# Second layer's taps, scales and sign thresholds made in the turning stage, their constants loaded during the mix

## The chip, the cores and the metric

The kernel runs on one core of a Trainium2 chip. The metric is the device time of one execution in microseconds (us). The kernel before took 2152.1 us, the median of three runs from 2143.68 to 2156.0 us.

## The reference

Two layers work on `x`, an array of 16 images x 32 channels x 256 x 256 numbers. The first normalizes `x` by groups of channels, takes 64 x 64 modes of a Hartley transform, mixes the channels with a weight for each mode and transforms back. The second normalizes again, takes signs, convolves 3 x 3 with the signs of a weight, scales, shifts, clips at zero and adds the result.

```
x = x + _L0_conv_ref(_gn(x), L0_conv_weight, L0_conv_bias)
...
xb = _binarize_act(x)          # sign of the group-normalized x
wb = _binarize_weight(weight)  # +1 or -1
out = lax.conv_general_dilated(xb, wb, ...)
inv = gamma / jnp.sqrt(running_var + EPS)
out = out * inv + (beta - running_mean * inv)
x = x + jax.nn.relu(out)
```

Only the sign of the normalized `x` is used, so the second group norm needs just a threshold for each image and channel. It follows from the means of `x` and the first layer's bias.

## The kernel before

Five stages follow one another, each in a block of its own, and no engine starts a block before all have left the one before it: weights, the forward transform, the mix of channels, the turning of the spectrum (the second block of `mix_stage`, from 1028 us), and `inverse_stage` (from 1110.7 us to the end), which transforms back and does all of the second layer.

**Turning stage.** For each of the 16 images b, TensorE (PE) multiplies 68 times (`put`, L750) into PSUM buffer `v_ps[b % 2]`, ScalarE (ACT) writes the high half of the result into `zf` (L792), VectorE (DVE) the low half (L772, L774, counted by `z_lo`), and SyncE (SP) stores `zf` to `zfreq` in HBM. PE begins image b only when DVE has finished image b - 2 (`pe.wait_ge(z_lo, 3 * (b - 1))`). The stage ends when the last store has landed.

**Inverse stage.** An image has 8 chunks (`CHUNKS`) of 32 rows, 128 chunks in all. They run through a software pipeline (`run`): a chunk's inverse transform (`over_w`, L1143), the sum with `x` in the tile `y` (`add_x`, L1032), sign (L1084), the two copies of sign rows in `split` (by a DMA from SP, L892, and by DVE, L1047), convolution (`conv`, L1171), scale and clip (L1090), second sum (`finish`, L1039), store (L1096). SP's queue holds, in this order for each step, the copy of sign rows of the chunk before, which waits for its sign, and the load of `x` three chunks ahead.

Before the first chunk, the transform over the height is made for the whole first image and for one part of the second: nine times `over_h` on PE (L1129), high half on ACT (`z_high`, L1076), low half on DVE (`z_low`, L979). Three PSUM tiles take turns, so the fourth `over_h` waits for the first `z_low`. DVE does the second layer's set-up among this: `set_taps` (L986 to L996: 36 small copies into `taps`) stands ahead of the first `z_low`, `set_cuts` (L1003 to L1011) behind the second. `set_taps` waits for four constants that SP loads between the parts of `z_raw` (L919 to L922), `set_cuts` for a power on GpSimd (POOL, L954) and a product on PE (L1188).

Of the kernel before, what the change touches and what calls it, by code (L numbers as in the profile page):

```python
# [28 lines left out]
F32 = mybir.dt.float32  # L29
F16 = mybir.dt.float16  # L30
BF16 = mybir.dt.bfloat16
ALU = mybir.AluOpType
# [22 lines left out]
ROOT2 = (1393, 985)  # L55

# [503 lines left out]
def mix_stage(nc, w_16, w_in, load_weights, w_row0, spec, zfreq, consts):  # L560
# [5 lines left out]
    with ExitStack() as outer:  # L566
# [4 lines left out]
        eyes_in = outer.enter_context(nc.semaphore("eyes_in"))  # L571
        with ExitStack() as ctx:
# [8 lines left out]
            with nc.Block() as block:  # L581
                @block.sync
                def _(sp):
                    def load_spectrum(ch, i):
                        for q in range(4):
                            for role, ri in ((0, 1), (1, 0)):
                                sp.dma_start(s_16[q:128:4, i, role, :, :, :].rearrange("c b a v -> c b (a v)"),
                                             spec[ri, :, :, QS[q], bass.ds(4 * ch + 1, 4), :].rearrange("c b a v -> c b (a v)")).then_inc(s_in[i], 16)

                    load_spectrum(0, 0)  # L590
                    load_spectrum(1, 1)
                    for e, of in enumerate(("c_eye16", "c_eye_minus", "c_eye_rest")):
# [112 lines left out]
        with ExitStack() as ctx:  # L705
# [4 lines left out]
            turned = sem("rows_turned")  # L710
# [19 lines left out]
            with nc.Block() as block:  # L730
# [10 lines left out]
                def _(pe):  # L741
                    pe.wait_ge(eyes_in, 48)
# [18 lines left out]

                @block.vector
                def _(dve):
                    def image(j, i, first):
# [33 lines left out]
def inverse_stage(nc, x, zfreq, out, w1, columns, consts, mean_x, out_scale):  # L798
# [4 lines left out]
    with ExitStack() as ctx:  # L803
# [15 lines left out]
        conv_w = sb("conv_w", [128, C, 9])  # L819
        conv_b = sb("conv_b", [128, C, 9], BF16)  # L820
        taps = sb("taps", [128, 4, 3, C], BF16)
        cols = sb("cols", [128, 5])
        inv = sb("inv", [128, 1])
        root = sb("root", [128, 1])
        half_r = sb("half_r", [128, 1])
        nothing = sb("nothing", [128, 32], F16)
        tmp = sb("tmp", [128, 1])
        shift = sb("bn_shift", [128, 1])
        of_group = sb("of_group", [128, G])
        pair = sb("pair", [128, 128])  # L830
        by_group = sb("by_group", [128, NB, G])
        mean_c = sb("mean_c", [128, NB])
        bias_dev = sb("bias_dev", [128, 1])
        cut = sb("cut", [128, NB])
# [6 lines left out]
        consts_in, setup, taps_set, bias_avg, cut_set = sem("inv_consts_in"), sem("setup"), sem("taps_set"), sem("bias_avg"), sem("cut_set")  # L841
        rooted, dft_consts_in = sem("bn_rooted"), sem("dft_consts_in")
# [29 lines left out]
        with nc.Block() as block:  # L872
            @block.sync
            def _(sp):
# [57 lines left out]
            def _(pool):  # L932
# [18 lines left out]
                nc.gpsimd.memset(nothing[:, :], 0.0).then_inc(rooted, 1)  # L951
                pool.wait_ge(rooted, 1)
                pool.wait_ge(setup, 6)
                nc.gpsimd.tensor_tensor(root[:, :], tmp[:, :], half_r[:, :], ALU.pow).then_inc(rooted, 1)  # L954
                pool.wait_ge(rooted, 2)
# [4 lines left out]
            def _(dve):  # L960
                n = [0]

                def in_turn(ins):

                    ins.then_inc(setup, 1)
                    n[0] += 1
                    dve.wait_ge(setup, n[0])

                in_turn(nc.vector.memset(half_r[:, :], -0.5))
                for rows_at in (whole, split):  # L970
                    for column in (0, W + 1):
                        in_turn(nc.vector.memset(rows_at[:, :, column:column + 1], 0.0))
# [10 lines left out]
                def set_taps():  # L983

                    dve.wait_ge(consts_in, 16 * 4)
                    in_turn(nc.vector.tensor_scalar(tmp[:, :], cols[:, 4:5], EPS_BN, None, ALU.add))  # L986
                    in_turn(nc.vector.memset(taps[:, :, :, :], 0.0))

                    in_turn(nc.vector.tensor_scalar(conv_b[:, :, :], conv_w[:, :, :], 0.0, 2.0, ALU.is_ge, ALU.mult))
                    in_turn(nc.vector.tensor_scalar(conv_b[:, :, :], conv_b[:, :, :], -1.0, None, ALU.add))  # L990
                    for r_out, held in enumerate(((0, 1, -2, -1), (0, 1, 2, 3), (0, 1, 2, 3), (4, 5, 2, 3))):
                        for r, row in enumerate(held):
                            lanes, ky = slice(32 * r, 32 * r + 32), row - r_out + 1
                            if 0 <= ky <= 2:
                                for kx in range(3):
                                    ins = nc.vector.tensor_copy(taps[lanes, r_out, kx, :], conv_b[lanes, :, 3 * ky + kx])  # L996
                    in_turn(ins)
                    dve.sem_inc(taps_set, 1)

                def set_cuts():  # L1000

                    dve.wait_ge(rooted, 2)
                    in_turn(nc.vector.tensor_tensor(inv[:, :], cols[:, 1:2], root[:, :], ALU.mult))  # L1003
                    in_turn(nc.vector.tensor_tensor(tmp[:, :], cols[:, 3:4], inv[:, :], ALU.mult))
                    in_turn(nc.vector.tensor_tensor(shift[:, :], cols[:, 2:3], tmp[:, :], ALU.subtract))

                    in_turn(nc.vector.tensor_tensor(by_group[:, :, :], mean_x[:, :, :], of_group[:, :].unsqueeze(1).to_broadcast((128, NB, G)), ALU.mult))
                    in_turn(nc.vector.tensor_reduce(out=mean_c[:, :], in_=by_group[:, :, :], axis=AX.X, op=ALU.add))
                    dve.wait_ge(bias_avg, 1)
                    in_turn(nc.vector.tensor_tensor(bias_dev[:, :], cols[:, 0:1], w_ps[0][:, 0, 0:1], ALU.subtract))  # L1010
                    in_turn(nc.vector.tensor_scalar(cut[:, :], mean_c[:, :], -1.0, bias_dev[:, :], ALU.mult, ALU.add))  # L1011
                    dve.sem_inc(cut_set, 1)

# [21 lines left out]
                def finish(j, i, k, q):  # L1035
# [3 lines left out]
                    nc.vector.scalar_tensor_tensor(out=s, in0=act_out[:, q, :, :], scalar=cols[:, 0:1], in1=s,  # L1039
# [9 lines left out]
                def step(at, there):  # L1049
                    if there(0):  # L1050
                        j, i, k = at(0)
                        if k == 0:
                            nc.vector.tensor_copy(cut_now[:, i:i + 1], cut[:, bass.ds(2 * j + i, 1)])
# [16 lines left out]
            def _(act):  # L1070
# [15 lines left out]
                def relu(j, i, k, q, first):  # L1086
                    act.wait_ge(conv_done, QC * chunks_before(j, i, k) + q + 1)
                    if not first:
                        act.wait_ge(o_done, QC * chunks_before(j, i, k) + q - 1)
                    nc.scalar.activation(act_out[:, q, :, :], c_ps[q][:, :, :], ACT.Relu,  # L1090
                                         bias=shift[:, :], scale=inv[:, :]).then_inc(relu_done, 1)
# [21 lines left out]
                act.wait_ge(cut_set, 1)  # L1113
# [3 lines left out]
            def _(pe):  # L1117
# [29 lines left out]
                def conv(j, i, k, q, first):  # L1147
# [10 lines left out]
                    for two in range(2):  # L1158
# [7 lines left out]
                        for part in range(max(map(len, parts))):  # L1166
                            for kx in range(3):
                                for r in (1, 2, 0, 3):
                                    if part < len(parts[r]):
                                        to, m, lanes, tile, b = parts[r][part]  # L1170
                                        ins = nc.tensor.matmul(c_ps[q][32 * r:32 * r + 32, to:to + m, :], taps[lanes, r, kx, :],  # L1171
# [15 lines left out]
                pe.wait_ge(consts_in, 16 * 4)  # L1187
                nc.tensor.matmul(w_ps[0][:, 0, 0:1], pair[:, :], cols[:, 0:1], start=True, stop=True).then_inc(bias_avg, 1)  # L1188
# [4 lines left out]
                pe.wait_ge(taps_set, 1)  # L1193
                pe.wait_ge(cut_set, 1)
# [11 lines left out]
def build(nc, x, w0, w1, columns, out, consts):  # L1206
# [5 lines left out]
    with ExitStack() as ctx:  # L1212
# [3 lines left out]
        w_in = [ctx.enter_context(nc.semaphore(f"rows_in{i}")) for i in range(2)]  # L1216
        with nc.sbuf_tensor("w_piece", [128, W_PLACES, 2, 4 * M * C * C // 128], F16) as w_piece:
            weight_stage(nc, w0, w_pairs, w_row0, consts, out_scale, w_piece, w_stored)
            with nc.sbuf_tensor("x_or_w", [128, C * 512], F32) as x_or_w:
# [15 lines left out]
                mix_stage(nc, w_16, w_in, load_weights, w_row0, spec, zfreq, consts)  # L1235
        inverse_stage(nc, x, zfreq, out, w1, columns, consts, mean_x, out_scale)
# [16 lines left out]
```

## Time and profile before

| | |
|---|---|
| runs | 2143.68, 2152.1, 2156.0 us |
| the profiled execution's own time | 2149.74 us |
| its span in the profile | 2146.9 us |
| mean granted TensorE clock | 0.846 of full speed |
| busy share of the span: PE, DVE, ACT, POOL | 69%, 80%, 60%, 35% |

The span lacks 2.84 us that lie around it. The shares are averages over stages with different limits, so the change is to be read from the stretch about 1028 to 1150 us, in which all that it moves stands.

### The profile page before, as it was taken

What the parts mean: (1) busy time and instruction counts of PE and PEld (TensorE: products, weight loads), DVE (VectorE), ACT (ScalarE), POOL (GpSimd) and SP (SyncE); (2) the same over time, 40 slices, a digit from 0 to 9 for tenths busy, and PEclk for the clock granted to TensorE, in tenths of its full rate; (3) what the DMA queues carried; (4) which work ended last, traced back from release to release, by engine and by line L of the source; (5) the groups of instructions that cost most, each with busy time, mean ns of one, the idle gap of its engine ahead of it and who ended that gap; (6) DMA issues with size and microseconds to landing.
All of it is one profiled execution on the core that took longest, in us unless ns stands there. A gap on an engine that the chain in (4) does not pass through costs nothing. (4 is left out here: it accounts for less than half of the span.)

```text
span 2146.9 us, 63345 instructions
## 1 busy us (share of the span) xinstructions
PE 1473.8 (69%) x25430; PEld 1064.2 (50%) x25430; DVE 1724.6 (80%) x2817; ACT 1298.7 (60%) x1187; POOL 743.5 (35%) x308
## 2 busy tenths in 40 slices
PE   0046766767657674444967888788888888888886
PEld 0046665666656664444964444444444444444443
DVE  7699988989889992211348999899898989989886
ACT  1577867878688882111225676566666656667665
POOL 0068877888778882000011110111210112121000
PEclk9987777777678877555888999899899999989998
DMA  7976656656565647777248999999999999999999
GB/s 314 354 253 207 219 189 208 201 190 216 196 209 190 221 161 245 240 258 240 83 144 186 312 311 322 302 310 317 295 330 291 320 306 303 320 293 325 311 324 290
DMA packets 193971, 552.99 MB, mean 258 GB/s; under 512 B 34720, under 2 KB 69664, under 8 KB 157856
## 3 DMA queue, kind: packets, MB, share of 16 engines
q1 hardware_dynamic: 164000, 405.61, 60.6%
q10 hardware_dynamic: 29696, 143.31, 19.3%
q8 instruction: 223, 3.65, 0.7%
q14 instruction: 52, 0.43, 0.1%
HBM read 346.56 MB, written 168.96 MB: 240 GB/s over the span
## 5 line engine op out<-in xcount | busy, mean ns | idle before, releaser
L430 POOL TENSOR_TENSOR g_lo<-x_or_w,g_hi 128x2048 f16<-128x2048 f32 x128 | 519.6, 4081 | 0.7 <-DVE g_hi L371 0.6
L1171 PE MATMUL c_ps<-whole,taps 128*32 128x512 bf16 x3120 | 418.2, 399 | 95.6 <-DMA split<-whole 86.5
L1171 PE MATMUL c_ps<-split,taps 128*32 128x512 bf16 (+2 forms) x3168 | 418.8, 392 | 0.0
L1032 DVE SCALAR_TENSOR_TENSOR y<-w_ps,out_scale,y 128x512 f32<-128x512 f32 x512 | 359.5, 739 | 66.2 <-PE w_ps L1143 60.6
L941 POOL TENSOR_TENSOR zin<-z_raw,nothing 128x1024 f16<-128x1024 f16 (+1 forms) x45 | 148.3, 3323 | 716.8 <-DMA z_raw<-zfreq 716.8
L1084 ACT ACTIVATE whole<-y,cut_now 128x2048 bf16<-128x2048 f32 x128 | 256.7, 2005 | 230.9 <-DVE y L1032 149.2
L1090 ACT ACTIVATE act_out<-c_ps,bn_shift,inv 128x1024 f32<-128x1024 f32 x256 | 305.8, 1196 | 102.0 <-PE c_ps L1171 71.8
L525 PE MATMUL y_ps<-bh,g_hi 128*128 128x68 f16 x4096 | 291.6, 222 | 94.7 <-POOL g_lo L430 62.9
L1039 DVE SCALAR_TENSOR_TENSOR y<-act_out,cols,y 128x1024 f32<-128x1024 f32 x256 | 338.4, 1323 | 20.7 <-ACT act_out L1090 12.7
L1143 PE MATMUL w_ps<-iw,zrow 128*128 128x256 f16 (+1 forms) x2048 | 299.5, 288 | 45.7 <-issue 31.3
L525 PEld LDWEIGHTS y_ps<-bh,g_hi 128*128 128x128 f16 x4096 | 274.4, 116 | 105.1 <-POOL g_lo L430 68.4
L341 DVE BATCH_NORM_STATS2 st<-x_or_w 128x6 f32<-128x512 f32 x512 | 309.2, 673 | 10.6 <-DMA x_or_w<-x 10.6
L450 ACT ACTIVATE x_or_w<-x_or_w,shift,rstd 128x1024 f32<-128x1024 f32 x256 | 297.0, 1239 | 21.4 <-POOL shift L421 21.4
L525 PE MATMUL y_ps<-bh,g_lo 128*128 128x68 f16 x2048 | 286.4, 222 | 0.0
L1171 PEld LDWEIGHTS c_ps<-whole,taps 128*32 128x32 bf16 x3120 | 141.1, 99 | 280.3 <-issue 149.1
L1143 PEld LDWEIGHTS w_ps<-iw,zrow 128*128 128x128 f16 (+1 forms) x2048 | 184.3, 102 | 176.3 <-issue 85.4
L525 PEld LDWEIGHTS y_ps<-bh,g_lo 128*128 128x128 f16 x2048 | 237.3, 118 | 0.0
L463 ACT CAST g_hi<-x_or_w 128x1024 f16<-128x1024 f32 (+1 forms) x128 | 181.6, 1469 | 0.0
L511 PE MATMUL st_ps<-mv,avg 128*128 128x4 f32 x128 | 29.4, 300 | 212.6 <-DVE mv L346 196.0
L1171 PEld LDWEIGHTS c_ps<-split,taps 128*32 128x32 bf16 (+1 forms) x3168 | 151.4, 99 | 18.8 <-issue 11.2
L1129 PE MATMUL h_ps<-ih,zin 128*64 128x256 f16 x1952 | 132.3, 279 | 36.4 <-DVE zrow L979 34.9
L659 PE MATMUL t_ps<-s,x_or_w 128*32 128x32 f16 (+1 forms) x4288 | 80.9, 248 | 109.9 <-issue 90.6
(79 smaller groups left out, 1913.2 us busy)
## 6 DMA issues: line engine op xcount, KB each, us to landing
x_or_w<-x SPq DMA_DIRECT2D x128, 1024.0 KB, 5.3
y<-x SPq DMA_DIRECT2D x512, 256.0 KB, 6.8
out<-y ACTq DMA_DIRECT2D x512, 256.0 KB, 6.6
x_or_w<-w_pairs SPq DMA_DIRECT2D x64, 512.0 KB, 7.2
split<-whole SPq DMA_DIRECT2D x96, 258.0 KB, 8.3
s<-spec SPq DMA_DIRECT2D x64, 260.0 KB, 4.7
wt<-w SPq DMA_DIRECT2D x8, 2048.0 KB, 22.8
w_pairs<-w_piece SPq DMA_DIRECT2D x16, 1024.0 KB, 4.1
```

The lines of the kernel that those rows point to most:

```text
L341: ins = nc.vector.bn_stats(st[:, c, :], xin[:, k, c, :])
L430: nc.gpsimd.tensor_tensor(g_lo[:, k % 2, half_of(h), :], xin[:, k, half_of(h), :], g_hi[:, k % 2, half_of(h), :], ALU.subtract).then_inc(l ...
L450: ins = nc.scalar.activation(xin[:, k, c, :], xin[:, k, c, :], ACT.Identity, bias=shift[:, k, g:g + 1], scale=rstd[:, k, g:g + 1])
L463: nc.scalar.copy(g_hi[:, k % 2, c, :], xin[:, k, c, :]).then_inc(hi_act, 1)
L525: ins = nc.tensor.matmul(y_ps[half_unit][:, c, FN * h:FN * h + FN], g[:, k % 2, ch, w0:w0 + 128], bh[:, q, l, :], start=at == 0, stop=at = ...
L941: nc.gpsimd.tensor_tensor(zin[:, i, part, :, to:to + 32].rearrange("p s c m -> p (s c) m"), z_raw[:, i, part, :, of:of + 32].rearrange("p ...
L1032: nc.vector.scalar_tensor_tensor(out=s, in0=w_ps[q % 2][:, :, :], scalar=out_scale[:, :], in1=s, op0=ALU.mult, op1=ALU.add).then_inc(y_don ...
L1039: nc.vector.scalar_tensor_tensor(out=s, in0=act_out[:, q, :, :], scalar=cols[:, 0:1], in1=s, op0=ALU.add, op1=ALU.add).then_inc(o_done, 1)
L1084: nc.scalar.activation(whole[:, at:at + CB, 1:1 + W], y[:, k, :, :], ACT.Sign, bias=cut_now[:, i:i + 1]).then_inc(signed, 1)
L1090: nc.scalar.activation(act_out[:, q, :, :], c_ps[q][:, :, :], ACT.Relu, bias=shift[:, :], scale=inv[:, :]).then_inc(relu_done, 1)
L1143: ins = nc.tensor.matmul(w_ps[q % 2][:, c, :], zrow[0:rows_of[l], i, l, h0:h0 + 4, :].rearrange("v h c -> v (h c)"), iw[0:rows_of[l], l, : ...
L1171: ins = nc.tensor.matmul(c_ps[q][32 * r:32 * r + 32, to:to + m, :], taps[lanes, r, kx, :], tile[lanes, b:b + m, kx:kx + W], start=kx == 0, ...
```

## The change

The tiles of the set-up are now made in `build`, ahead of all others, and are handed to both stages as `layer`. The four loads stand in the mix stage behind the loads of `eyes`. The product of `pair` and `cols` is PE's first instruction of the turning stage, into a place of `v_ps[0]` that the images don't use. The power is POOL's only work there. `set_taps` and `set_cuts` stand in front of DVE's first instruction of that stage. The inverse stage keeps none of this and none of the waits for it.

```diff
@@ mix_stage, SP, behind the loads of eyes
+ sp.dma_start(layer.of_group[:, :], consts["c_group"]).then_inc(given_in, 16)
+ sp.dma_start(layer.pair[:, :], consts["c_pair"]).then_inc(given_in, 16)
+ sp.dma_start(layer.conv_w[:, :, :].rearrange("p o y -> p (o y)"), w1).then_inc(given_in, 16)
+ sp.dma_start(layer.cols[:, :], columns).then_inc(given_in, 16)
@@ mix_stage, second block, PE
+ pe.wait_ge(given_in, 64)
+ nc.tensor.matmul(v_ps[0][:, 12, 0, 0:1], layer.pair[:, :], layer.cols[:, 0:1], start=True, stop=True).then_inc(bias_avg, 1)
  pe.wait_ge(eyes_in, 48)
@@ second block, POOL
+ pool.wait_ge(setup, 2)
+ nc.gpsimd.tensor_tensor(layer.root[:, :], layer.tmp[:, :], layer.half_r[:, :], ALU.pow).then_inc(rooted, 1)
@@ second block, DVE, ahead of the two memsets of zf
+ in_turn(nc.vector.memset(layer.half_r[:, :], -0.5))
+ set_taps()
+ set_cuts()
@@ inverse_stage, SP, between load_z(0, 0) and the load of iw
- sp.dma_start(of_group[:, :], consts["c_group"]).then_inc(consts_in, 16)
- sp.dma_start(pair[:, :], consts["c_pair"]).then_inc(consts_in, 16)
- sp.dma_start(conv_w[:, :, :].rearrange("p o y -> p (o y)"), w1).then_inc(consts_in, 16)
- sp.dma_start(cols[:, :], columns).then_inc(consts_in, 16)
@@ inverse_stage, POOL and DVE
- pool.wait_ge(setup, 6)
- nc.gpsimd.tensor_tensor(root[:, :], tmp[:, :], half_r[:, :], ALU.pow).then_inc(rooted, 1)
...
- set_taps()
  for k in range(CHUNKS):
      z_low((0, 0, k), first_ps[k % 3])
-     if k == 1:
-         set_cuts()
@@ inverse_stage, PE (ACT's wait for cut_set goes too)
- pe.wait_ge(consts_in, 16 * 4)
- nc.tensor.matmul(w_ps[0][:, 0, 0:1], pair[:, :], cols[:, 0:1], start=True, stop=True).then_inc(bias_avg, 1)
...
- pe.wait_ge(taps_set, 1)
- pe.wait_ge(cut_set, 1)
```

The two functions themselves read as before, with `layer.` before their tiles. Since the tiles of the set-up are now made first (4,448 bytes for each partition, every tile rounded up to 32 bytes), all later tiles lie 4,448 bytes higher: `y` began at byte 111,008 of its partition, which is 160 past a multiple of 256, and begins at 115,456, which is a multiple of 256. `x_or_w`, `wt`, `w_piece`, `whole`, `zf` and `z_raw` move in the same way.

DVE at the start of the inverse stage, before:

```order
L972 MEMSET split 128x32 [waits setup] x2
L1016 COPY zin<-z_raw 128x64x32 [waits z_in0,setup]
L1016 COPY zin<-z_raw 128x32x32 x2
L986 TENSOR_SCALAR tmp<-cols 128x1 [waits inv_consts_in]
L987 MEMSET taps 128x192 [waits setup]
L989 TENSOR_SCALAR conv_b<-conv_w 128x288 [waits setup]
L990 TENSOR_SCALAR conv_b<-conv_b 128x288 [waits setup]
L996 COPY taps<-conv_b 32x32 [waits setup]
L996 COPY taps<-conv_b 32x32 x35
L979 SCALAR_TENSOR_TENSOR zrow<-h_ps,zrow 96x256x4 [waits setup,zrow_hi]
L979 SCALAR_TENSOR_TENSOR zrow<-c_ps,zrow 96x256x4 [waits zrow_hi]
L1003 TENSOR_TENSOR inv<-cols,root 128x1 [waits bn_rooted]
```

The same place now:

```order
L996 MEMSET split 128x32 x2
L1010 COPY zin<-z_raw 128x64x32 [waits z_in0,rows_set]
L1010 COPY zin<-z_raw 128x32x32 x2
L1004 SCALAR_TENSOR_TENSOR zrow<-h_ps,zrow 96x256x4 [waits zrow_hi]
L1004 SCALAR_TENSOR_TENSOR zrow<-c_ps,zrow 96x256x4 [waits zrow_hi] x2
```

The first `z_low` now follows the three copies into `zin`, and no other instruction stands among the nine `z_low`.

DVE at the start of the turning stage now, from the copies into `taps` on (six rows stand ahead of these; before, the first rows there were the two memsets of `zf`):

```order
L800 COPY taps<-conv_b 32x32 x35
L806 TENSOR_TENSOR inv<-cols,root 128x1 [waits bn_rooted,setup]
L807 TENSOR_TENSOR tmp<-cols,inv 128x1 [waits setup]
L808 TENSOR_TENSOR bn_shift<-cols,tmp 128x1 [waits setup]
L810 TENSOR_TENSOR by_group<-mean_x,of_group 128x256 [waits setup]
L811 TENSOR_REDUCE mean_c<-by_group 128x16 [waits setup]
L813 TENSOR_TENSOR bias_dev<-cols,v_ps 128x1 [waits bias_avg,setup]
L814 TENSOR_SCALAR cut<-mean_c,bias_dev 128x16 [waits setup]
L833 MEMSET zf 64x64 [waits setup]
L833 MEMSET zf 64x64
L828 TENSOR_TENSOR zf<-v_ps,zf 128x32x32 [waits z_hi,spare_set]
```

48 instructions moved in front of the low half of image 0.

## Rows read from the trace of the kernel before

**Rows 1.** Chain that ended last, pieces in order of time: start, length, what.

```profile
1116.59 1.40 DVE zin L1016 x3
...
1119.02 0.37 DVE taps L996 x3
...
1120.96 5.61 DVE taps L996 x3
...
1130.79 1.23 DVE zrow L979
...
1135.13 4.67 DVE zrow L979 x4
...
1143.23 0.14 DVE cut_now L1053
```

**Rows 2.** Timeline, inverse stage's start: start, length, engine, instructions, [idle before <-releaser].

```profile
1117.32 0.58 PE L1188 MATMUL w_ps<-cols,pair 128*128 128x1 f32 x2 [13.26 <-DMA cols<-columns]
1117.90 0.15 DVE L986 TENSOR_SCALAR tmp<-cols 128x1 f32<-128x1 f32 x1
...
1118.63 1.92 PE L1129 MATMUL h_ps<-ih,zin 128*64 128x256 f16 x16 [0.72 <-DMA iw<-c_iw]
...
1120.58 1.02 ACT L1076 ACTIVATE zrow<-h_ps 128x1024 f16<-128x1024 f32 x1 [14.95 <-PE h_ps L1129]
1120.83 7.63 POOL L941 TENSOR_TENSOR zin<-z_raw,nothing 128x2048 f16<-128x2048 f16 x3 [2.07 <-DMA z_raw<-zfreq]
1122.28 1.94 ACT L1076 ACTIVATE zrow<-c_ps 128x1024 f16<-128x1024 f32 x2 [0.67 <-PE c_ps L1129]
...
1133.07 0.15 DVE L1003 TENSOR_TENSOR inv<-cols,root 128x1 f32<-128x1 f32 x1
...
1134.74 0.23 DVE L1011 TENSOR_SCALAR cut<-mean_c,bias_dev 128x16 f32<-128x16 f32 x1
```

**Rows 3.** Line L996: duration in ns, least/median/most, first and last start.

```profile
L996 DVE COPY taps<-conv_b x36: 169/176/3647, 1119.0 to 1130.5; 32x32 bf16<-32x32 bf16 x36
```

**Rows 4.** Line L979, the same columns.

```profile
L979 DVE SCALAR_TENSOR_TENSOR zrow<-h_ps,zrow x122: 1207/1213/1221, 1130.8 to 2066.5; 96x1024 f16<-96x1024 f32 x122
```

**Rows 5.** Stretches: us; PE, PEld, DVE, ACT, POOL busy; PEclk, DMA share, GB/s.

```profile
1122.00:1124.00 2.00, 1.11 (x20) 0.81 (x16) 2.00 (x1) 1.72 (x2) 2.00 (x1) 0.98 1.07 238
1139.00:1148.00 9.00, 6.25 (x72) 4.29 (x69) 8.04 (x11) 4.47 (x4) 0.00 (x0) 1.00 0.02 5
```

**Rows 6.** Timeline of SP's queue, inverse stage's start.

```profile
1113.61 0.58 SPq L919 DMA_DIRECT2D of_group<-c_group  x1
...
1115.66 0.43 SPq L923 DMA_DIRECT2D iw<-c_iw  x1
```

**Rows 7.** DMA issues between 1125.2 and 1128 us: KB each, median us to landing.

```profile
y<-x SPq DMA_DIRECT2D x5, 256.0 KB, 12.0
```

**Rows 8.** Timeline, turning stage's start.

```profile
1028.57 0.11 DVE L777 MEMSET zf<- 64x64 f16 x1 [0.82 <-PEq L581]
...
1035.23 1.23 DVE L772 TENSOR_TENSOR zf<-v_ps,zf 128x1024 f16<-128x1024 f32 x1 [6.22 <-ACT zf L792]
...
1036.76 0.32 DVE L772 TENSOR_TENSOR zf<-v_ps,zf 64x32 f16<-64x32 f32 x1
...
1038.37 1.60 ACT L792 ACTIVATE zf<-v_ps 128x1024 f16<-128x1024 f32 x3 [3.25 <-PE v_ps L750]
```

**Rows 9.** Timeline of the mix stage's start, SP's queue alone.

```profile
855.29 0.43 SPq L593 DMA_DIRECT2D eyes<-c_eye_rest  x1
...
870.67 7.15 SPq L587 DMA_DIRECT2D s<-spec  x8
```

**Rows 10.** Stretches of the weight and inverse stages, columns as in rows 5.

```profile
10.00:30.00 20.00, 0.00 (x0) 0.00 (x0) 18.10 (x5) 0.00 (x0) 0.00 (x0) 1.00 1.00 428
1900.00:2100.00 200.00, 169.50 (x2109) 90.95 (x2097) 183.42 (x215) 134.33 (x103) 21.43 (x6) 0.96 1.01 320
```

**Rows 11.** Chain between 1200 and 2147 us, shares by line.

```profile
by line: issue 17.7%; DMA out<-y 13.9%; DMA split<-whole 13.5%; ACTq L1096 11.8%; SPq L901 8.5%; PE c_ps L1171 6.5%; DVE y L1032 6.5%; ACT act_out L1090 4.8%; SPq L885 3.6%; DVE zrow L979 3.2%; PE w_ps L1143 2.7%; DMA y<-x 2.4%; DVE y L1039
```

More of the change, by code:

```diff
@@ L26 @@
 from concourse import mybir
+from collections import namedtuple
 from contextlib import ExitStack
@@ L55 @@
 ROOT2 = (1393, 985)
+Layer = namedtuple("Layer", "conv_w conv_b taps cols inv root half_r tmp shift of_group pair by_group mean_c bias_dev cut")
 def halves(x):
@@ L556, in _, with mix_stage @@
                 run(pe, step)
-def mix_stage(nc, w_16, w_in, load_weights, w_row0, spec, zfreq, consts):
+def mix_stage(nc, w_16, w_in, load_weights, w_row0, spec, zfreq, consts, w1, columns, mean_x, layer):
     NB = spec.shape[2]
@@ L570, in mix_stage @@
         eyes = sb0("eyes", [128, 3, 128], F16)
-        eyes_in = outer.enter_context(nc.semaphore("eyes_in"))
+        eyes_in, given_in = (outer.enter_context(nc.semaphore(n)) for n in ("eyes_in", "given_in"))
         with ExitStack() as ctx:
@@ L709, in mix_stage @@
             v_ps = [ctx.enter_context(nc.psum_tensor(f"v_ps{i}", [128, 16, 4, C], F32)) for i in range(2)]
-            turned = sem("rows_turned")
+            turned, setup, rooted, bias_avg = sem("rows_turned"), sem("setup"), sem("bn_rooted"), sem("bias_avg")
+            NB = mean_x.shape[1]
             z_hi, z_lo, spare_set = sem("z_hi"), sem("z_lo"), sem("spare_set")
@@ L760, in _, with in_turn, set_taps, set_cuts @@
                         put(b, 8, [(8, one, one)]).then_inc(turned, 1)
+                @block.gpsimd
+                def _(pool):
+                    pool.wait_ge(setup, 2)
+                    nc.gpsimd.tensor_tensor(layer.root[:, :], layer.tmp[:, :], layer.half_r[:, :], ALU.pow).then_inc(rooted, 1)
                 @block.vector
                 def _(dve):
+                    n = [0]
+                    def in_turn(ins):
+                        ins.then_inc(setup, 1)
+                        n[0] += 1
+                        dve.wait_ge(setup, n[0])
+                    def set_taps():
+                        dve.wait_ge(given_in, 64)
+                        in_turn(nc.vector.tensor_scalar(layer.tmp[:, :], layer.cols[:, 4:5], EPS_BN, None, ALU.add))
+                        in_turn(nc.vector.memset(layer.taps[:, :, :, :], 0.0))
+                        in_turn(nc.vector.tensor_scalar(layer.conv_b[:, :, :], layer.conv_w[:, :, :], 0.0, 2.0, ALU.is_ge, ALU.mult))
+                        in_turn(nc.vector.tensor_scalar(layer.conv_b[:, :, :], layer.conv_b[:, :, :], -1.0, None, ALU.add))
+                        for r_out, held in enumerate(((0, 1, -2, -1), (0, 1, 2, 3), (0, 1, 2, 3), (4, 5, 2, 3))):
+                            for r, row in enumerate(held):
+                                lanes, ky = slice(32 * r, 32 * r + 32), row - r_out + 1
+                                if 0 <= ky <= 2:
+                                    for kx in range(3):
+                                        ins = nc.vector.tensor_copy(layer.taps[lanes, r_out, kx, :], layer.conv_b[lanes, :, 3 * ky + kx])
+                        in_turn(ins)
+                    def set_cuts():
+                        dve.wait_ge(rooted, 1)
+                        in_turn(nc.vector.tensor_tensor(layer.inv[:, :], layer.cols[:, 1:2], layer.root[:, :], ALU.mult))
+                        in_turn(nc.vector.tensor_tensor(layer.tmp[:, :], layer.cols[:, 3:4], layer.inv[:, :], ALU.mult))
+                        in_turn(nc.vector.tensor_tensor(layer.shift[:, :], layer.cols[:, 2:3], layer.tmp[:, :], ALU.subtract))
+                        in_turn(nc.vector.tensor_tensor(layer.by_group[:, :, :], mean_x[:, :, :], layer.of_group[:, :].unsqueeze(1).to_broadcast((128, NB, G)), ALU.mult))
+                        in_turn(nc.vector.tensor_reduce(out=layer.mean_c[:, :], in_=layer.by_group[:, :, :], axis=AX.X, op=ALU.add))
+                        dve.wait_ge(bias_avg, 1)
+                        in_turn(nc.vector.tensor_tensor(layer.bias_dev[:, :], layer.cols[:, 0:1], v_ps[0][:, 12, 0, 0:1], ALU.subtract))
+                        in_turn(nc.vector.tensor_scalar(layer.cut[:, :], layer.mean_c[:, :], -1.0, layer.bias_dev[:, :], ALU.mult, ALU.add))
+                    in_turn(nc.vector.memset(layer.half_r[:, :], -0.5))
+                    set_taps()
+                    set_cuts()
@@ L794, in _, with inverse_stage @@
                     all_images(act, image)
-def inverse_stage(nc, x, zfreq, out, w1, columns, consts, mean_x, out_scale):
+def inverse_stage(nc, x, zfreq, out, consts, layer, out_scale):
     NB = x.shape[0]
@@ L818, in inverse_stage @@
         act_out = sb("act_out", [128, 2, 4, W])
[L819 to L825, printed above, removed]
-        nothing = sb("nothing", [128, 32], F16)
[L827 to L834, printed above, removed]
+        nothing = sb("nothing", [128, 32], F16)
         cut_now = sb("cut_now", [128, 2])
@@ L840, in inverse_stage @@
         z_first = sem("z_first")
-        consts_in, setup, taps_set, bias_avg, cut_set = sem("inv_consts_in"), sem("setup"), sem("taps_set"), sem("bias_avg"), sem("cut_set")
-        rooted, dft_consts_in = sem("bn_rooted"), sem("dft_consts_in")
+        rows_set, nothing_set, dft_consts_in = sem("rows_set"), sem("nothing_set"), sem("dft_consts_in")
         z_in = [sem(f"z_in{i}") for i in range(2)]
@@ L949, in step @@
                             spread(j + 1, i, wait=True)
-                nc.gpsimd.memset(nothing[:, :], 0.0).then_inc(rooted, 1)
-                pool.wait_ge(rooted, 1)
-                pool.wait_ge(setup, 6)
-                nc.gpsimd.tensor_tensor(root[:, :], tmp[:, :], half_r[:, :], ALU.pow).then_inc(rooted, 1)
-                pool.wait_ge(rooted, 2)
+                nc.gpsimd.memset(nothing[:, :], 0.0).then_inc(nothing_set, 1)
+                pool.wait_ge(nothing_set, 1)
                 spread(0, 1, False)
@@ L960, in _ @@
             def _(dve):
[L961 to L969, printed above, removed]
                 for rows_at in (whole, split):
                     for column in (0, W + 1):
-                        in_turn(nc.vector.memset(rows_at[:, :, column:column + 1], 0.0))
+                        nc.vector.memset(rows_at[:, :, column:column + 1], 0.0).then_inc(rows_set, 1)
+                dve.wait_ge(rows_set, 4)
                 def z_low(m, of):
@@ L981, in z_low @@
                                                    op0=ALU.mult, op1=ALU.subtract).then_inc(z_lo, 1)
[L983 to L1012, printed above, removed]
                 dve.wait_ge(z_in[0], 64)
@@ L1038, in finish @@
                     s = y[:, k, 4 * q:4 * q + 4, :]
-                    nc.vector.scalar_tensor_tensor(out=s, in0=act_out[:, q, :, :], scalar=cols[:, 0:1], in1=s,
+                    nc.vector.scalar_tensor_tensor(out=s, in0=act_out[:, q, :, :], scalar=layer.cols[:, 0:1], in1=s,
                                                    op0=ALU.add, op1=ALU.add).then_inc(o_done, 1)
@@ L1052, in step @@
                         if k == 0:
-                            nc.vector.tensor_copy(cut_now[:, i:i + 1], cut[:, bass.ds(2 * j + i, 1)])
+                            nc.vector.tensor_copy(cut_now[:, i:i + 1], layer.cut[:, bass.ds(2 * j + i, 1)])
                     if there(0):
@@ L1090, in relu @@
                     nc.scalar.activation(act_out[:, q, :, :], c_ps[q][:, :, :], ACT.Relu,
-                                         bias=shift[:, :], scale=inv[:, :]).then_inc(relu_done, 1)
+                                         bias=layer.shift[:, :], scale=layer.inv[:, :]).then_inc(relu_done, 1)
                 def store(j, i, k):
@@ L1112, in _ @@
                 z_high((0, 1, 0), first_ps[CHUNKS % 3], False)
-                act.wait_ge(cut_set, 1)
                 run(act, step)
@@ L1170, in conv @@
                                         to, m, lanes, tile, b = parts[r][part]
-                                        ins = nc.tensor.matmul(c_ps[q][32 * r:32 * r + 32, to:to + m, :], taps[lanes, r, kx, :],
+                                        ins = nc.tensor.matmul(c_ps[q][32 * r:32 * r + 32, to:to + m, :], layer.taps[lanes, r, kx, :],
                                                                tile[lanes, b:b + m, kx:kx + W], start=kx == 0, stop=kx == 2)
@@ L1216, in build @@
         w_in = [ctx.enter_context(nc.semaphore(f"rows_in{i}")) for i in range(2)]
+        layer = Layer(*(ctx.enter_context(nc.sbuf_tensor(n, shape, d)) for n, shape, d in (
+            ("conv_w", [128, C, 9], F32),
+            ("conv_b", [128, C, 9], BF16),
+            ("taps", [128, 4, 3, C], BF16),
+            ("cols", [128, 5], F32),
+            ("inv", [128, 1], F32),
+            ("root", [128, 1], F32),
+            ("half_r", [128, 1], F32),
+            ("tmp", [128, 1], F32),
+            ("bn_shift", [128, 1], F32),
+            ("of_group", [128, G], F32),
+            ("pair", [128, 128], F32),
+            ("by_group", [128, NB, G], F32),
+            ("mean_c", [128, NB], F32),
+            ("bias_dev", [128, 1], F32),
+            ("cut", [128, NB], F32),
+        )))
         with nc.sbuf_tensor("w_piece", [128, W_PLACES, 2, 4 * M * C * C // 128], F16) as w_piece:
@@ L1234, in build @@
                 forward_stage(nc, x, spec, consts, mean_x, xin, load_weights)
-                mix_stage(nc, w_16, w_in, load_weights, w_row0, spec, zfreq, consts)
-        inverse_stage(nc, x, zfreq, out, w1, columns, consts, mean_x, out_scale)
+                mix_stage(nc, w_16, w_in, load_weights, w_row0, spec, zfreq, consts, w1, columns, mean_x, layer)
+        inverse_stage(nc, x, zfreq, out, consts, layer, out_scale)
 def kernel(x, L0_conv_weight, L0_conv_bias, L1_conv_weight, L1_conv_gamma, L1_conv_beta, L1_conv_running_mean, L1_conv_running_var):
```

## Prediction

> **What bounds the kernel now.** I read the chain of waits first, around the start of the inverse stage. There it runs along DVE alone: copies into `zin` until 1117.99 us, the copies into `taps` from 1119.02 on, the first `z_low` at 1130.79, the last `z_low` until the copy of `cut_now` at 1143.23 [rows 1]. The reader is to see one engine, with first the set-up and then the nine `z_low`, and the first chunk behind both. The timeline of the same stretch shows that the others wait for it: ACT had the first high half ready at 1121.60 (1120.58 and 1.02), 9.2 us before DVE took up the first `z_low`, and POOL doubled the second image's spectrum from 1120.83 to 1128.46 [rows 2]. The stretches say what else lies idle: between 1139 and 1148 us the DMA share is 0.02 [rows 5], while far inside the stage their share is 1.01 at 320 GB/s [rows 10]. The stage behind is therefore limited by transfers, and its head is a hole in them. An earlier first chunk starts all later transfers earlier, so I let the head's gain count in full.
>
> **The set-up leaves the head.** Now nothing stands between the copies into `zin` and the first `z_low` but the work that makes it ready. PE could not begin `over_h` before 1118.63, because it waited for `iw` [rows 2]. The load of `iw` is issued 2.05 us earlier (1115.66 moves to 1113.61, where the four loads stood [rows 6]), so PE then waits for the copies into `zin`, 1117.99, and begins at about 1118.05. That moves everything on PE and ACT by 0.6. The first high half ends at 1121.0 and the first `z_low` runs from 1121.1 to 1122.3 (1.21 each [rows 4]). The second high half came 1.7 after the first (1122.28 after 1120.58 [rows 2]), at 1121.7, so it ends at 1122.75 (two took 1.94, and the first of two is the longer at 1.02) and the second `z_low` begins at 1122.8. From there PE (some 1.1 at the higher clock) and ACT (1.0) are both a little faster than DVE, and back to back `z_low` takes 4.67 / 4 = 1.17 [rows 1]. Eight of these end at 1122.8 + 9.4 = 1132.2, against 1143.3 before: 11.1 us less. As a cross-check, the first `z_low` starts 9.7 earlier, the cuts between the second and third took 2.0 (1133.07 to 1134.97 and the change-over [rows 2]), and the new wait between the first two gives back 0.5: 11.2.
>
> Bounds: TensorE's granted clock in the profile was at its higher level, 2.4 GHz, in 1122 to 1124 (0.98 [rows 5]), after it had worked since 1118.63. If it stayed at 1.2 GHz, each `over_h` would take 1.92 [rows 2] and nine of them with a last high and low half would end at 1118.05 + 17.3 + 2.3 = 1137.6, a gain of 5.7. Above, 11.4 if no `z_low` waits at all. I take 11.1, since the clock rose within 4 us here.
>
> Does something else become late? `x` of the first chunk: SP issued the sixteen loads from 1118.6, the last five landed 12.0 after their issue, which was before 1128 [rows 7], so by 1140. They go out 2.05 earlier and all four chunks are there by 1138. The first chunk needs only the first four loads, at 1132, and the fourth chunk's sum comes some 15 us later still. The second image's spectrum on POOL is ready at about 1126.5 (2.05 earlier than 1128.46 [rows 2, 6]), and the ninth `over_h` needs it at 1128.6.
>
> POOL and DVE: the longest copy into `taps` took 3647 ns, the median one 176 [rows 3], and a group of three took 5.61 while POOL was at work [rows 1, 2]. `z_low` never took over 1221 ns in 122 executions, though POOL worked beside some of them [rows 4]. So POOL's 7.6 us, which now lies over the `z_low`, costs these nothing. In the turning stage POOL has only the power.
>
> **What the turning stage pays.** DVE: from `tmp` to the first copy 1.12 (1117.90 to 1119.02 [rows 1, 2]); 36 copies at 1.94 for five groups of three (1119.02 to 1120.96 [rows 1]), so 12 x 0.39 = 4.7; the cuts 1.9; the memsets of `half_r` and `zf` with their waits, an estimate of 0.8 from the 0.3 that one of them with its wait takes. From 1028.57 this ends at 1037.1. The low half of image 0 was due at 1035.23 and took until 1037.08, thus 1.85 [rows 8]; it now ends at 1038.95. Behind it in the order PE waits with image 2. It is free for that when image 1 is done, just before ACT took that up at 1038.37 [rows 8]. On PE the product of `pair` adds up to 0.58 in front [rows 2], so it is free at 1038.9 and the wait is next to nothing. The shift of 0.6 to 0.8 then goes through to the end of the stage, since PE sets the pace there (ACT waited 3.25 for it [rows 8]). I take 0.8. Bounds: 0, if the product is hidden, and 7.7, if the 36 copies took what they took in the head (11.8 from 1119.02 to 1130.79 [rows 1]) in place of 4.7: 7.1 us more, nearly all of it on PE's wait. I stay near the low end, because what made them long, POOL, isn't there.
>
> **The four loads in the mix.** SP issued the last `eyes` at 855.72 and next at 870.67 [rows 9]: four issues of 0.43 to 0.58 [rows 6] lie in that wait, and the data are there 170 us before use. Zero; without that cover it would be 1.9.
>
> **Sum.** 2149.74 (the span of 2146.9 and 2.84 around it) - 11.1 + 0.8 = 2139.4. The median of the runs is 2.4 above the profiled one, so the same sum gives 2141.8 there. I predict 2141.
>
> **A rule that says otherwise.** The tile `y` moves from 160 bytes past a multiple of 256 to a multiple of it. Row: `wt` lay at the same 160 bytes and was loaded at 428 GB/s with the DMA share at 1.00 [rows 10], more than the stage with `y` ever needs, so I give the new place no effect. No row here isolates it.
>
> **The rivals.**
> - *Moved tiles shorten the transfers* (the mechanism beside which the page stands). A row of `y` has 8192 bytes, so 160 bytes are 2.0% of it. Waits for `out<-y` and `y<-x` are 16.3% of the chain from 1200 to 2147 us [rows 11], 154 us, of which 2% is 3; if instead all 940 us at full DMA share [rows 10] shrank by 2%, it would be 19. With the head: 2120 to 2139, say 2131. Against it: the 428 GB/s. 0.12.
> - *The head's gain is absorbed*, because the transfers of the stage set the end and were started early anyway. For: the share of 1.01 [rows 10]. Against: the four chunks' loads are over by 1139, and then the DMA engines stand still [rows 5]. Time: the sum without the 11.1, some 2150 to 2153. 0.09.
> - *The copies are as slow in the turning stage as in the head.* 7.1 us more: 2149 by the median. For: they are the same instructions. Against: no POOL beside them. 0.08.
> - *Slower: the moved tiles lengthen the transfers.* Place: the 128 chunks from 1143 to 2147, 7.84 us each. From 1.0% per chunk (0.08 us) on the head's 10.3 is gone, from 2.1% (0.165 us) on the kernel is over 0.5% slower; at 2.5% it would take 2141 + 25 = 2166. For: the stage is at full DMA share [rows 10]. Against: its tiles come to rounder addresses. 0.06.
>
> **How the numbers follow.** My forecast has 0.65. Its own range is 2136 to 2147: 2141.8 with 11.4 and 0 gives 2140.7, with 5.7 and 0.8 it gives 2147; below that I leave 5 us, as the runs of before lie 4 to 8 us from their median. For 8 in 10 I stretch the low end half way to the first rival, 2130, and the high end past the third, 2149. A difference of 0.5% is 10.8 us, about what a measurement can tell from none, so the bound lies at 2141.3, in the middle of my case: 0.33 of its 0.65 falls below, with the first rival 0.45 faster. Same: 0.32 and the second and third, 0.49. Slower: 0.06.
>
> **What would show it.** In the changed profile: DVE's 36 copies at about 0.13 us apart in the turning stage, none over 0.3; the first low half there about 1.9 later than the first high half, and PE's wait for image 2 under 0.5; the turning stage 0.6 to 0.8 longer; the first `z_low` 3.1 after the copies into `zin`, `cut_now` 14.2 after them instead of 25.2; DMA idle before the first sign copy for 1 to 2 us instead of 9; the 128 chunks still at 7.84 each. It is wrong if the chunks' mean changes by over 0.04 us, since that is 5 us, or if PE's clock stays down in the head.

## The result, and the profile after

The changed kernel took 2127.86 us (median of 7 runs, 2117.34 to 2131.75) beside 2143.68 us (7 runs) of the kernel before: ratio 0.9913 with a 95% interval of 0.989 to 0.9937, so 0.9% faster. The forecast had the sign, but 2127.86 lies below its range of 2130 to 2149.

The page of the profile after, its head and part 1:

```profile
span 2129.3 us, 63342 instructions
## 1 busy us (share of the span) xinstructions
PE 1469.3 (69%) x25430; PEld 1064.6 (50%) x25430; DVE 1715.1 (81%) x2817; ACT 1298.3 (61%) x1187; POOL 746.1 (35%) x308
```

The span is 17.6 us shorter than the 2146.9 of before. The timeline of the turning stage after (start, length, engine, instructions, [idle before <-releaser]):

```profile
1024.57 0.56 PE L751 MATMUL v_ps<-cols,pair 128*128 128x1 f32 x2 [1.41 <-PEq L584]
...
1025.83 4.86 DVE L800 COPY taps<-conv_b 32x32 bf16<-32x32 bf16 x36
1030.27 1.61 ACT L848 ACTIVATE zf<-v_ps 128x1024 f16<-128x1024 f32 x3 [6.70 <-PE v_ps L760]
...
1032.43 0.24 DVE L814 TENSOR_SCALAR cut<-mean_c,bias_dev 128x16 f32<-128x16 f32 x1
...
1033.44 1.23 DVE L828 TENSOR_TENSOR zf<-v_ps,zf 128x1024 f16<-128x1024 f32 x1
...
1034.98 0.30 DVE L828 TENSOR_TENSOR zf<-v_ps,zf 64x32 f16<-64x32 f32 x1
1035.24 1.58 ACT L848 ACTIVATE zf<-v_ps 128x1024 f16<-128x1024 f32 x3 [3.35 <-PE v_ps L760]
1035.33 12.87 PEld L760 LDWEIGHTS v_ps<-eyes,t_sp 128*64 128x64 f16 x176 [0.27 <-DVE zf L828]
...
1040.64 1.60 ACT L848 ACTIVATE zf<-v_ps 128x1024 f16<-128x1024 f32 x3 [3.82 <-PE v_ps L760]
```

The set-up runs beside PE; the 36 copies take 4.86 us together. The first low half starts only when the set-up is through, at 1033.44, and PE's loads for image 2 wait 0.27 us for its end. ACT's second and third start are 5.40 apart, 4.94 before. The line of the copies says how even they are (the columns of [rows 3]):

```profile
L800 DVE COPY taps<-conv_b x36: 170/180/198, 1025.8 to 1030.5; 32x32 bf16<-32x32 bf16 x36
```

The longest took 198 ns, where it was 3647 in the head before [rows 3]. The head of the inverse stage after, in the timeline:

```profile
1112.28 0.59 SPq L959 DMA_DIRECT2D iw<-c_iw  x1
...
1115.11 1.40 DVE L1010 COPY zin<-z_raw 128x2048 f16<-128x2048 f16 x3 [5.03 <-DMA z_raw<-zfreq]
...
1116.66 1.92 PE L1119 MATMUL h_ps<-ih,zin 128*64 128x256 f16 x16 [13.90 <-DVE zin L1010]
1118.10 7.62 POOL L977 TENSOR_TENSOR zin<-z_raw,nothing 128x2048 f16<-128x2048 f16 x3 [8.58 <-DMA z_raw<-zfreq]
...
1119.67 1.22 DVE L1004 SCALAR_TENSOR_TENSOR zrow<-h_ps,zrow 96x1024 f16<-96x1024 f32 x1 [3.16 <-ACT zrow L1067]
...
1121.38 1.22 DVE L1004 SCALAR_TENSOR_TENSOR zrow<-c_ps,zrow 96x1024 f16<-96x1024 f32 x1 [0.49 <-ACT zrow L1067]
...
1131.01 0.14 DVE L1044 COPY cut_now<-cut 128x1 f32<-128x1 f32 x1
...
1136.60 0.50 SPq L932 DMA_DIRECT2D split<-whole  x1
```

From the end of the copies into `zin` (1116.51) to `cut_now` it takes 14.5 us, before 25.2 [rows 1]; PE now waits for `zin`, no longer for `iw` [rows 2], and POOL's 7.6 us lie over `z_low` at 1.22 each without a trace.

So far the order of the work is as forecast. But the stretches show gains where no instruction moved. First the kernel after, between 50 and 90 us (weights) and over the 128 chunks (columns as in [rows 5]):

```profile
1131.01:2129.30 998.29, 821.71 (x10232) 444.17 (x10232) 903.60 (x1032) 654.40 (x503) 143.33 (x42) 0.95 1.00 308
50.00:90.00 40.00, 0.00 (x0) 0.00 (x0) 33.43 (x15) 28.56 (x15) 0.00 (x0) 1.00 0.83 341
```

Then the same of the kernel before:

```profile
50.00:90.00 40.00, 0.00 (x0) 0.00 (x0) 32.59 (x14) 28.63 (x15) 0.00 (x0) 1.00 0.83 331
1143.23:2146.90 1003.67, 826.63 (x10233) 445.10 (x10232) 905.09 (x1032) 654.61 (x503) 140.66 (x42) 0.93 0.99 306
```

The weights move at 341 GB/s instead of 331, and the chunks take 998.3 us instead of 1003.7. The weights' stores to `w_pairs` show the same in the list of DMA issues (KB each, median us from issue to landing), after and then before:

```profile
w_pairs<-w_piece SPq DMA_DIRECT2D x16, 1024.0 KB, 3.9
```

```profile
w_pairs<-w_piece SPq DMA_DIRECT2D x16, 1024.0 KB, 4.1
```

### The profile page after: what moved, and what is told of

Its sections match the earlier page's. It is cut to its first block and busy times, and to the rows that moved or that the text cites. A ratio compares the mean times of both kernels' runs of the same rounds, so it can differ in the third digit from the quotient of the medians.

```text
span 2129.3 us, 63342 instructions
## 1 busy us (share of the span) xinstructions
PE 1469.3 (69%) x25430; PEld 1064.6 (50%) x25430; DVE 1715.1 (81%) x2817; ACT 1298.3 (61%) x1187; POOL 746.1 (35%) x308
## 5 line engine op out<-in xcount | busy, mean ns | idle before, releaser
L1030 DVE SCALAR_TENSOR_TENSOR y<-act_out,cols,y 128x1024 f32<-128x1024 f32 x256 | 342.7, 1339 | 22.8 <-ACT act_out L1081 14.1
L1133 PEld LDWEIGHTS w_ps<-iw,zrow 128*128 128x128 f16 (+1 forms) x2048 | 183.2, 101 | 167.1 <-issue 82.6
## 6 DMA issues: line engine op xcount, KB each, us to landing
wt<-w SPq DMA_DIRECT2D x8, 2048.0 KB, 22.6
```

The source lines that it names most:

```text
L1133: ins = nc.tensor.matmul(w_ps[q % 2][:, c, :], zrow[0:rows_of[l], i, l, h0:h0 + 4, :].rearrange("v h c -> v (h c)"), iw[0:rows_of[l], l, : ...
```

## The experiments

Theory A: the set-up's move gives about what was forecast, and the rest comes from the tiles' new places on multiples of 256 bytes. Theory B: the rest is chance from run to run. The table holds what all kernels measured: the place of the tiles modulo 256 (early stages / inverse stage), the ratio to the kernel before with its interval, and from one profile each GB/s in 50 to 90 us, the mix (SP's first load of `s` to PE's first product of the turning stage), the turning stage (to SP's load of `ih`), the head (copies into `zin` done to `cut_now`) and the chunks (`cut_now` to the end), in us.

| kernel | place | ratio | GB/s | mix | turning | head | chunks |
|---|---|---|---|---|---|---|---|
| before | 160/160 | 1 | 331 | 187.1 | 82.4 | 25.2 | 1003.7 |
| after | 0/0 | 0.9913 (0.989 to 0.9937) | 341 | 184.8 | 84.8 | 14.5 | 998.3 |
| e1 | 0/0 | 0.9966 (0.9946 to 0.9987) | 341 | 185.7 | 83.3 | 26.8 | 1000.0 |
| e2 | 160/160 | 0.9942 (0.992 to 0.9965) | 332 | 186.1 | 84.7 | 14.7 | 1003.1 |
| e3 | 192/192 | 1.0007 (0.9988 to 1.0025) | 331 | 186.8 | 83.3 | 25.3 | 994.9 |
| e4 | 0/0 | 0.9924 (0.9899 to 0.9949) | 341 | 187.0 | 82.9 | 13.9 | 994.7 |
| e5 | 160/0 | 0.9985 (0.9967 to 1.0002) | 331 | 189.7 | 82.6 | 25.4 | 1000.5 |
| e6 | 0/160 | 0.9991 (0.9976 to 1.0007) | 341 | 184.3 | 83.7 | 27.2 | 1004.3 |
| e7 | 128/128 | 0.9982 (0.9963 to 1.0001) | 333 | 184.2 | 83.3 | 26.8 | 995.8 |
| e8 | 160/160 | one run, 2156.93 us | 331 | 189.2 | 83.0 | 25.3 | 1008.6 |

**The place alone.**

```diff
+ ctx.enter_context(nc.sbuf_tensor("spacer", [128, 24], F32))
  mean_x = ctx.enter_context(nc.sbuf_tensor("mean_x", [128, NB, G], F32))
```

> The kernel before with an unused tile of 96 bytes made first, so that all later tiles lie 96 bytes higher and y, x_or_w, wt, w_piece, whole, zf and z_raw begin on multiples of 256 bytes, as in the changed kernel; nothing else differs. Theory A, the places of the tiles give what exceeds the head's gain: the mix becomes about 3.7 us shorter (187.3 to 183.6), the 128 chunks 5 us, the weights 1 us, in all 8 to 10 us, ratio 0.995 to 0.996; the turning stage may be 1.3 us longer. Theory B, the excess is chance from run to run: ratio 0.998 to 1.002, mix at 187.

Measured: 0.9966, an interval that excludes no change. By this ratio 96 unused bytes save 7.3 us (2.8 to 11.6); the medians, 2141.33 (12 runs) and 2144.91 (26 runs), lie only 3.6 us apart. Its weights' stretch:

```profile
50.00:90.00 40.00, 0.00 (x0) 0.00 (x0) 33.42 (x15) 28.61 (x15) 0.00 (x0) 1.00 0.83 341
```

Theory B falls for the weights; for the whole kernel the interval speaks against it. The reverse, the changed kernel with `[128, 40]` (160 bytes) as spacer:

> The changed kernel with an unused tile of 160 bytes made first, so that the tiles lie 160 bytes past multiples of 256 again, as in the kernel before. What stays is the set-up's move alone. Theory A: 8 to 10 us slower than the changed kernel, ratio to before 0.995 to 0.996, with the mix at 187 and the chunks at 7.84 us each. Theory B: as the changed kernel, ratio 0.991.

Measured: 0.9942, 12 us (8 to 17) below before. The move alone is worth what the forecast's sum says (10.3 of 2149.74, ratio 0.9952). The weights are back at 332 GB/s. e1 and e2 multiplied give 0.9908, the changed kernel has 0.9913. The intervals of this kernel and of the changed one overlap, so the reverse alone doesn't show what the place gives to the whole.

The same spacer with `[128, 8]` (32 bytes):

> The kernel before with an unused tile of 32 bytes made first: the tiles lie 192 bytes past multiples of 256, so they are multiples of 64 but not of 256 or 128. If a multiple of 64 is what counts, ratio 0.995 to 0.996 as theory A expects of the 96 bytes; if it must be 256, ratio 0.999 to 1.001; theory B: the latter too.

Measured: 1.0007 and 331 GB/s:

```profile
50.00:90.00 40.00, 0.00 (x0) 0.00 (x0) 32.60 (x14) 28.57 (x15) 0.00 (x0) 1.00 0.84 331
```

A multiple of 64 isn't enough. With `[128, 56]` (224 bytes):

> The kernel before with 224 bytes made first, so that the tiles are multiples of 128 but not of 256. If only a multiple of 256 counts: 0.999 to 1.001, and the weights end at 97.4 us; if a multiple of 128 is enough: 0.9955 to 0.998 and 96.4.

Measured: 0.9982, not to be told from 1 nor from e1, and 333 GB/s. In the weights' stretch a multiple of 128 gives a fifth of the effect at most; for the whole kernel this stays open.

**Which stage has it.** In e5 the 96 bytes stand in front of `ih` in `inverse_stage`, in e6 beside `w_piece`, so that they are freed ahead of the inverse stage.

```diff
+ spacer = sb("spacer", [128, 24])
  ih = sb("ih", [128, 4, H], F16)
```

> The kernel before with an unused tile of 96 bytes made first in the inverse stage alone: y, whole and z_raw begin on multiples of 256 bytes, all tiles of the earlier stages stay 160 past one. If the places act on the inverse stage's transfers (its chunks were 5.4 us shorter in the changed kernel's profile): ratio 0.997 to 0.998. If they act on the earlier stages alone: 0.999 to 1.001. If the inverse stage gets all of the 7.3 us that e1_before_plus96 gained: 0.9966.

> The kernel before with the 96 bytes made in front of w_piece and freed ahead of the inverse stage: the tiles of the weights, the forward transform, the mix and the turning stage begin on multiples of 256 bytes, those of the inverse stage stay 160 past one. If the early stages gain (weights 1.0 us, mix 1 to 2 us in the profiles): ratio 0.998 to 0.999, and the constants behind the weights are issued at 96.4 instead of 97.4 us. If all lies in the inverse stage: 1.000, with 97.4.

Measured: 0.9985 and 0.9991, which is 0.44 and 0.26 of e1's gain, and neither is clear of 1; multiplied they give 0.9976, inside e1's interval. One part of the gain is plain in the profiles: the constants behind the weights are issued at 96.3 to 96.4 us in all four kernels with early place 0 and at 97.2 to 97.4 in all others, so the weights give about 1 us. The rest isn't located. The mix takes 184.3 to 185.7 with early place 0 and 186.1 to 189.7 with 160, but e4 (place 0) has 187.0 and e7 (place 128) 184.2. The chunks take 994.7 to 1000.5 with inverse place 0, 1003.1 to 1008.6 with 160; but e3 and e7 (192 and 128) are at 995 too, so a single profile of the chunks doesn't settle it.

The longer heads of e1, e6 and e7 (26.8 to 27.2 us) have another cause: in their profiles TensorE's granted clock was 0.56, 0.51 and 0.57 in the ten us from its restart behind the first `z_low` (1128, 1129 and 1128 us), beside 0.81 in before (from 1132). That is the lower of its two levels, 1.2 GHz, for most of the stretch, though PE had waited for DVE just ahead of it for 8.7 to 9.8 us, much like the 9.0 us in before. There the median product into `c_ps` took 418 to 421 ns, 273 in all the other kernels. So the profiles of e1, e6 and e7 contain a loss of 1.6 to 2.0 us in the head. Why the clock stayed low isn't shown.

**What the turning stage pays.** e4 takes the set-up out of it:

```diff
@@ mix_stage, first block, DVE (the product of pair behind PE's first chunk, the power on POOL)
+ in_turn(nc.vector.memset(layer.half_r[:, :], -0.5))
+ set_taps()
+ set_cuts()
  negate(0, 1, 128 * 5)
```

> The changed kernel with the whole set-up moved once more, from the turning stage into the mix, in front of DVE's last negation, where DVE waited 11.4 us for a load; the product of pair stands on PE behind the first chunk there, the power on POOL. If the turning stage pays for the set-up (PE's 0.6 and the wait for the late first low half), it becomes 1.0 to 1.2 us shorter, and if all of the 2.4 us by which it grew is the set-up's, 2.4. The mix stays as it is, since 8.5 us of DVE fit into 11.4. Ratio to before 0.990 to 0.991.

Measured: the turning stage is 82.9 instead of 84.8 and 84.7, like the others without the set-up (82.4 to 83.7). So the set-up costs there 1.7 us on average (84.75 against 83.1 for the eight kernels without). In e4 DVE still waited 3.95 us for its load behind the set-up, so on DVE there was room for it:

```profile
1012.98 0.23 DVE L673 TENSOR_SCALAR cut<-mean_c,bias_dev 128x16 f32<-128x16 f32 x1
...
1017.16 0.44 DVE L678 TENSOR_SCALAR s<-s 128x1040 f16<-128x1040 f16 x1 [3.95 <-DMA s<-spec]
```

But e4's mix is 2.2 us longer than the changed kernel's, where the same was expected; some 0.7 us of it stands ahead of the set-up. Whether the set-up is free in the mix is therefore not shown. The ratio of 0.9924 can't be told from that of the changed kernel; 1.7 us is less than these runs separate.

**The loads alone.** The four `dma_start` move to the mix, their tiles to `build`, and the set-up stays where it was.

> The kernel before with the four constants loaded during the mix and nothing else moved; the set-up stays in the head, the tiles stay 160 bytes past a multiple of 256. The prediction's own step: PE begins with over_h some 0.6 us earlier, POOL doubles the second image 2 us earlier, and DVE's copies into taps still stand in POOL's way: the head from the copies into zin to cut_now stays 24 to 25.5 us instead of 25.2. Rival: the head's length came from the loads, so it falls to under 20.

Measured: a head of 25.3 us, as before. The kernel's only run took 2156.93 us, more than all 29 runs of before beside it (2140.33 to 2150.52); from one run nothing is read on the whole time. The copies still stand in POOL's way:

```profile
1120.93 11.69 DVE L995 COPY taps<-conv_b 32x32 bf16<-32x32 bf16 x36
1121.64 7.65 POOL L940 TENSOR_TENSOR zin<-z_raw,nothing 128x2048 f16<-128x2048 f16 x3 [0.98 <-DMA z_raw<-zfreq]
```

The rival falls: the loads' early place by itself is worth nothing to the head; the copies and cuts have to leave DVE.

**The transfers by themselves.** Four kernels that only load `x` into one tile and store from another:

```diff
+ for r in range(4):
+     sp.dma_start(got[32 * r:32 * r + 32, n % SLOTS, :, :], rows(x, b, r, k)).then_inc(x_in[n % SLOTS], 16)
...
+     act.dma_start(rows(out, b, r, k), given[32 * r:32 * r + 32, n % SLOTS, :, :]).then_inc(out_done[n % SLOTS], 16)
```

> No layer at all: this kernel only moves data. It loads the 128 chunks of x in the shapes of the inverse stage into one tile with four places and stores as many chunks from a second tile that is filled with zeros once; each store waits for the load of its chunk, and each load for the store that frees its place. Both tiles begin on multiples of 256 bytes. At 320 GB/s the 268 MB take some 840 us. It is the standard for the next three.

> The same with the tile that is loaded 160 bytes past a multiple of 256. Theory A, a transfer costs more when it writes a tile that begins off the boundary: 0.3 to 2% above e9_copy_0_0 (3 to 17 us). Theory B, the place of a tile doesn't matter to transfers and the chunks' difference came from elsewhere: within 0.2%.

> The same with the tile that is stored from 160 bytes past a multiple of 256. By the skill's rule on reads that begin below the start (261 beats in place of 256 for 8192 bytes) an estimated 2% of the stores' part, 0.3 to 1% in all; theory B: within 0.2%.

> Both tiles 160 bytes past, as y was in the kernel before: the sum of the two differences. From the profiles of the whole kernels (chunks 6.5 us of 1004 shorter on average with the tiles on the boundary) 0.6%, so some 5 us above e9_copy_0_0; theory B: none.

Measured, as medians of four or five runs: 712.97 us (693.79 to 735.87), 731.64 (727.39 to 744.97), 717.15 (706.79 to 724.9) and 707.86 (703.5 to 729.87). The runs of one kernel differ by up to 6%. By the medians the loaded tile alone off the boundary looks 2.6% slower and both off looks fastest; by the fastest run of each, both on the boundary is fastest. No cost of the place can be read from that: these four decide nothing on the 8192-byte rows of `y`. All four stay well below the 840 us that the first expectation worked out from 320 GB/s: between 100 and 600 us, e9 moved 369 GB/s and e12 391, at a DMA share of 1.01 and 1.02. A DMA share of 1 thus doesn't mean that 320 GB/s is the most that can be moved.

## Why the prediction was wrong

Two terms of the sum failed: the place of the tiles, which it put at nothing, and the time that it started from. The miss is 13.9 us, from 2141.8 by the sum to 2127.86.

**The place.** "I give the new place no effect" rested on one row, `wt` at 428 GB/s in spite of its 160 bytes [rows 10]: a high rate, but without the rate at the other place beside it. The comparison shows the effect in the same stage: the stores of `w_piece`, whose rows have 4096 bytes, run at 341 GB/s on the boundary and at 331 to 333 off it, some 3% apart, and land in a median of 3.9 us instead of 4.1, in all the kernels above. The loads of `wt` land in a median of 22.6 us on the boundary, 22.7 to 22.8 off it. For the whole kernel e1 gives 7.3 us (2.8 to 11.6), of which the weights explain about 1; e2, the move without the new place, has a median of 2134.0 us, inside the forecast's range.

**The starting time.** The sum began at the profiled run's 2149.74 us or, for its 2141.8, at the median of three runs, 2152.1. Seven runs of the same kernel have a median of 2143.68, which is 8.4 us lower, and the 26 runs beside e1 have 2144.91. From 2143.68 the same 10.3 us lead to 2133.4, inside the range of 2130 to 2149. So 8.4 of the 13.9 us come from the starting time. The other 5.5 come from a gain of 15.8 us between the medians, in place of 10.3; e1's interval for the place holds them. The starting time alone doesn't explain the miss: the forecast's ratio, 0.9952, lies outside the measured 0.989 to 0.9937.

The first rival, to which I gave 0.12, names the right cause, but in the transfers of `y`, where no run shows it. That its span of 2120 to 2139 holds the 2127.86 is in part luck, since it hung on the same starting time.

By the Trainium skill's page "DMA: Bandwidth & Descriptors", section "How a descriptor splits into AXI transactions", a 4096-byte row costs an estimated 133 beats of 32 bytes instead of 128 (3.9%) at 160 past a boundary, 134 at 192 and 132 at 128. The trace agrees in the order, with 331, 331, 333 and 341 GB/s for 160, 192, 128 and 0, and the size is a little smaller, 3%. By the same rule a row of `y` would cost an estimated 2%. The chunks show 0.6% in the profiles (998 against 1005 us, means of four each), but e3, off the boundary, has 994.9, and e5's whole time bears out an insignificant 0.15%, so for `y` no run here shows the cost.

Point by point:

- *The head* was sized right: 11.1 us forecast; before and after differ by 10.7 from `zin` to `cut_now`. The first `z_low` starts 3.16 after the copies (forecast 3.1) and `cut_now` comes after 14.5 (14.2).
- *The gain goes through.* The DMA share is 1.03 from 1126 to 1135 us and low only for a short time ahead of the first copy of sign rows at 1136.60, where it was low for 9 us before [rows 5]; e2, with only the move in it, keeps 12 us (8 to 17). The rival that the gain is absorbed falls. The stretches, with the columns of [rows 5]:

```profile
1126.00:1135.00 9.00, 6.70 (x70) 4.53 (x66) 7.92 (x10) 3.81 (x5) 0.00 (x0) 0.82 1.03 223
1135.50:1136.50 1.00, 0.94 (x8) 0.58 (x6) 0.40 (x1) 1.00 (x2) 0.00 (x0) 1.00 0.14 33
```

- *The turning stage* was mis-sized: 0.8 forecast, 1.7 measured. The product (0.56) and the wait for image 2 add up, where I had let one hide the other, and the steps of the next few images are some 0.1 longer each.
- *The copies* take 0.135 each there (4.86 over 36); the rival with 7.1 us more falls. In the head they were long beside POOL's work. By the Trainium skill's page "SBUF — State Buffer", section "SBUF: two separate sides", a POOL instruction and a DVE instruction in a mode with two ports, or with two inputs in SBUF, lock a shared pair of ports: the one that starts first holds it for the whole instruction, and the other waits. The trace agrees, with 3647 ns for the longest copy [rows 3] beside POOL's three operations of 7.63 us together [rows 2] and none over 198 ns without them; in which mode the copies ran, it doesn't say.
- *The loads in the mix* cost nothing that shows: SP issued them between 854 and 857 us, in a wait that lasted until 869.91, and the mix with the loads in it (after 184.8, e2 186.1, e8 189.2) lies in the same range as without them (184.2 to 189.7).

One of the forecast's own signs of error was met: the chunks' mean changed by 0.04 us, from 7.84 to 7.80. It doesn't point at the place, though: in e3, off the boundary, the mean is 7.77.

## What to carry to other kernels

A change that allocates tiles earlier moves all tiles behind it: compare their addresses modulo 256 before you credit the edit, and put the edit and the address apart with an unused tile. Small set-up work is worth moving out of a pipeline's head, above all where another engine's work there makes it longer. A high rate in one row doesn't exclude a cost of some per cent: it takes the row of the other case. And the time that a forecast starts from needs as many runs as its result: here three runs put it 8 us too high, nearly as much as the whole change was to give.

## What the runs showed that I had not expected

96 unused bytes made the kernel 0.34% (0.13 to 0.54) faster by the ratio of the runs, and 32 did nothing that can be seen. How the gain divides between the stages beyond the weights' 1 us, and why the bare copies don't show it, stays open. So does the reason for which TensorE's clock stayed low in the heads of e1, e6 and e7.
